# A four-layer graph network: who applies the second and third norm

**Trace summary.** How to read it: one execution, slowest core, us unless ns; L and a number is a source line. 1 busy time by engine, 2 the same in 40 slices (tenths; PEclk the granted TensorE clock), 3 DMA queues, 4 the chain that set the end, 5 groups by cost and what they waited for, 6 DMA issues and landing times.

```text
span 2656.4 us, 42982 instructions
## 1 busy us (share of the span) xinstructions
PE 2131.7 (80%) x12980; PEld 1050.7 (40%) x12980; DVE 1989.8 (75%) x6135; ACT 1218.6 (46%) x1489; POOL 1582.1 (60%) x1608
## 2 busy tenths in 40 slices
PE   2100448898889989898989898998989898989898
PEld 1000226333553256334643355325633463336422
DVE  7533537888888888988888888888898868745663
ACT  3100313267335754366426743575436632572254
POOL 4777777675767576776767576757677676100000
PEclk9999968999999999999999999999999999998999
DMA  5556435844577446834584457745673357210100
GB/s 155 124 66 67 74 68 70 108 74 109 74 107 95 109 76 72 117 93 97 70 108 78 109 74 107 95 109 76 73 115 77 80 50 104 21 48 9 30 20 9
DMA packets 122229, 213.73 MB, mean 80 GB/s; under 512 B 41794, under 2 KB 67524, under 8 KB 121988
## 3 DMA queue, kind: packets, MB, share of 16 engines
q0 software_dynamic: 51200, 104.96, 36.9%
q1 hardware_dynamic: 60036, 70.77, 8.8%
q10 hardware_dynamic: 10752, 35.13, 4.2%
HBM read 176.75 MB, written 8.39 MB: 70 GB/s over the span
## 4 chain that ended last, share of the span: by engine, by line
PE 49%; DVE 17%; issue 12%; POOL 9%; ACT 8%; DMA 2%; ACTq 1%; DVEq 0%; SPq 0%; POOLq 0%
POOL rows L462 9%; PE ps L1713 8%; PE ps L1584 8%; PE ps L1700 7%; PE ps L1676 7%; PE ps L1702 7%; DVE U L879 3%; ACT U L1235 3%; PE ps L1622 3%; PE ps L1624 2%; DVE rows L675 1%; ACT U L1221 1%; ACTq L1215 1%; PE ps L1397 1%; DVE parts L764 1%
## 5 line engine op out<-in xcount | busy, mean ns | idle before, releaser
L462 POOL DMA_INDIRECT rows<-hscr,idx x1600 | 1580.9, 988 | 690.4 <-issue 542.3
L1235 ACT ACTIVATE U<-ps 128x1024 f32<-128x1024 f32 x512 | 521.9, 1024 | 338.7 <-PE ps L1702 323.4
L887 DVE CUSTOM_DVE_ANT_0 junk<-ps,mb 128x512 bf16<-128x512 f32 x768 | 510.8, 691 | 127.8 <-PE ps L1676 117.8
L1700 PE MATMUL ps<-U 99*128 99x512 bf16 x1024 | 390.1, 381 | 10.3 <-ACT U L1221 7.0
L1702 PE MATMUL ps<-mT,identbig 128*128 128x512 fp8e4 x1024 | 388.7, 380 | 0.0
L1676 PE MATMUL ps<-U 96*128 96x512 bf16 x768 | 292.7, 381 | 21.2 <-DVE mxp L887 9.6
L1713 PE MATMUL ps<-U,vaug 128*17 128x512 f32 x2048 | 270.0, 598 | 38.9 <-ACT U L1235 38.2
L1507 PE MATMUL ps<-identb,onesb 128*128 128x512 bf16 (+1 forms) x1224 | 277.2, 364 | 1.8 <-ACT U L1169 1.8
L1584 PEld LDWEIGHTS ps<-haug,U 128*128 128x128 f32 x2048 | 275.7, 209 | 3.7
L1584 PE MATMUL ps<-haug,U 128*128 128x131 f32 x2048 | 277.0, 295 | 0.0
L800 DVE SCALAR_TENSOR_TENSOR U<-U,dcs,ps 128x1024 f32<-128x1024 f32 x128 | 163.4, 1278 | 100.5 <-PE ps L1624 75.6
(11 more groups left out here) (194 smaller groups left out, 2867.9 us busy)
## 6 DMA issues: line engine op xcount, KB each, us to landing
adjk<-in_adj SPq DMA_DIRECT2D x64, 512.0 KB
adjm<-in_adj ACTq DMA_DIRECT2D x64, 512.0 KB, 3.8
rows<-hscr,idx POOLq DMA_INDIRECT x1600
U<-parts SPq DMA_DIRECT2D x720, 32.0 KB
x<-in_x SPq DMA_DIRECT2D x8, 512.0 KB, 4.2
hscr<-hA SPq DMA_DIRECT2D x8, 512.0 KB
out_x<-U SPq DMA_DIRECT2D x8, 512.0 KB
U<-parts ACTq DMA_DIRECT2D x48, 32.0 KB
```

The source lines that it names most:

```text
L462: pool.indirect_dma_start(out=rows[:, t % 2, k * C:(k + 1) * C], out_offset=None, in_=hscr[par][:, :], in_offset=bass.IndirectOffsetOnAxis ...
L887: V.tensor_tensor_reduce(out=junk[:, n * HALF:(n + 1) * HALF], in0=ps[:, MXB + n, :], in1=mb[:, t, n * HALF:(n + 1) * HALF], scale=1.0, sc ...
L1235: A.activation(PT3[:, n % 2, 2 * m:2 * m + 2, :], ps[:, 2 * m:2 * m + 2, :], ACT.Exp).then_inc(p_ready.sem, 1)
L1700: M(o, stackk[0:KS, h, k * P:(k + 1) * P], stackq[0:KS, h, ih * HALF:(ih + 1) * HALF], start=True, stop=False)
```

**Starting point.**

| what | value |
|---|---|
| median of 3 runs | 2657.43 us |
| profiled execution, its own time | 2658.25 us |
| span of the profile | 2656.4 us |
| PE busy | 2131.7 us (80%) |
| DVE busy | 1989.8 us (75%) |
| ACT busy | 1218.6 us (46%) |
| POOL busy | 1582.1 us (60%) |
| chain that ended last | PE 49%, DVE 17%, issue 12%, POOL 9%, ACT 8% |

**Computes.**

```python
def _layernorm(x, axis=-1, eps=1e-05):
    m = jnp.mean(x, axis=axis, keepdims=True)
    v = jnp.var(x, axis=axis, keepdims=True)
    return (x - m) / jnp.sqrt(v + eps)

h = jnp.maximum(_layernorm(x), 0.0)
x = x + _L0_gnn_ref(adj, h, L0_gnn_W, L0_gnn_b)        # max over the first 25 neighbours, then a projection
h = jnp.maximum(_layernorm(x), 0.0)
x = x + _L1_gnn_ref(h, adj, L1_gnn_W, L1_gnn_a)        # additive attention, relu, elu
h = jnp.maximum(_layernorm(x), 0.0)
x = x + _L2_gnn_ref(h, adj, L2_gnn_W, L2_gnn_a)        # additive attention, leaky relu
h = jnp.maximum(_layernorm(x), 0.0)
x = x + _L3_gnn_ref(h, adj, ...)                       # attention with 8 heads
```

**Modification.** VectorE no longer writes tiles 0 to 3 of `xn` for l = 1 and l = 2. ScalarE writes all eight, in the order 0 to 7; it signals `xn_low` behind tile 3 and `xn_ready` behind tile 7. Each evacuation of ScalarE stands behind the eighth tile in its program. Nothing else differs; the arithmetic of a tile is the same scale and bias.

```diff
-            def apply_low(g, l):
-
-                dve.wait_ge(ch_lnB.sem, ch_lnB.of(g, (l + 1) * LN_STEPS))
-                dve.wait_ge(hT_full.sem, hT_full.of(g, 2 * l))
-                for t in range(4):
-                    last = V.tensor_scalar(xn[:, t, :], xB[:, t, :], lnB[:, t, 9:10], lnB[:, t, 11:12], ALU.mult, ALU.add)
-                last.then_inc(xn_low.sem, 1)
...
                 norm_rows_B(g, 1)
-                apply_low(g, 1)
                 beside(reduce_rows, 3)
...
                 norm_rows_B(g, 2)
-                apply_low(g, 2)
                 beside(reduce_rows, 4)
...
-            def apply_B(g, l, tiles):
+            def apply_B(g, l, tiles, done):
 
                 for t in tiles:
                     last = A.activation(xn[:, t, :], (xA if l == 0 else xB)[:, t, :], ACT.Identity,
                                         bias=lnB[:, t, 11:12], scale=lnB[:, t, 9:10])
-                last.then_inc(xn_ready.sem, 1)
+                last.then_inc(done.sem, 1)
...
-                apply_B(g, 0, range(4 * n, 4 * n + 4))
+                apply_B(g, 0, range(4 * n, 4 * n + 4), xn_ready)
 
-            def apply_high(g, l):
+            def apply_all(g, l):
 
                 act.wait_ge(ch_lnB.sem, ch_lnB.of(g, (l + 1) * LN_STEPS))
                 act.wait_ge(hT_full.sem, hT_full.of(g, 2 * l))
-                apply_B(g, l, range(4, T))
+                apply_B(g, l, range(4), xn_low)
+                apply_B(g, l, range(4, T), xn_ready)
...
-                apply_high(g, 1)
+                apply_all(g, 1)
                 relu_T(g, 1)
...
-                apply_high(g, 2)
+                apply_all(g, 2)
                 relu_T(g, 2)
```

**Effect.** The edit cost 0.99% of the run time.

The changed kernel took 2685.66 us (median of 4 runs, 2682.64 to 2687.37), the kernel before 2657.71 us in the same comparison (4 runs). The ratio is 1.0099, with a 95% interval of 1.0085 to 1.0112: about 26 us slower by the ratio, 28 us by the medians.

The account below looks back on a forecast made before the run. The prediction took latency, not an engine's total, to bound the kernel at both norms. Delays of 4.6 + 1.4 + 11.2 = 17 us, less a little absorbed, led to 2674 us, with 2665 to 2692 us to hold 8 times in 10.

Parts of the forecast that it names:

- The four tiles moved to ScalarE: At both norms, four more tiles in line end about 1.6 us later on ScalarE; products delayed 1.4 us, 16 times.
- its 0.8 us of slack: At l = 1, products end 0.8 us before the maxima begin; maxima start about 0.65 us later in seven graphs.
- At the third norm nothing gives the delay back: At l = 2, the split begins behind ScalarE's first copy, so the full delay reaches first scores: 8 times 1.4 us.
- The sum: Over both norms in eight graphs, 4.6 + 1.4 + 11.2 = 17 us slower, less a little that later waits absorb.
- If the clock falls at the other graphs too: TensorE idle around transposes gets a lower clock: up to 1.3 us more each norm, some 35 us in all; one chance in four.
- The other side: VectorE's 16 x 1.12 us = 18 us outweigh the latency; half back would end at 2648 us; faster given 0.04.

**Why the prediction was right on the direction and the range, and low on the time.**

**The main cause.** The change made the kernel 0.99% slower (26 us), in two parts of about equal size. VectorE's four normed tiles now stand in line with ScalarE's four, with the relus behind them, and that delays the products of `hT`. And TensorE, which sits idle longer meanwhile, is granted the lower clock just when it does these products. With eight more filler matmuls (work whose result nobody reads) at each second and third norm, five ahead of the transposes and three between their halves, the profile showed the higher level at 15 of 16 norms, and the changed kernel was 0.51% slower (0.34 to 0.67) than the kernel before; that is the chain, some 13.5 us of 2658. The other 0.48%, some 13 us by the ratios and 11 us by the medians (2685.66 and 2674.72 us), went away with the filler. The five fillers ahead of the transposes gave the kernel before nothing that could be measured (ratio 1.0001, 0.9985 to 1.0018). Runs at the same mean clock agree: at 0.967 four runs of the changed kernel with filler and four of the kernel before had medians 13.5 us apart.

**The four tiles moved to ScalarE cost about 1.6 us in line, and delay the products by 1.4 us.** Right, a little high. Eight tiles took 3.19 us on ScalarE and four had taken 1.65, so 1.54 us more. At the full clock the products of the second norm ended 5.72 us behind ScalarE's first tile, in place of 4.48: 1.24 us later. How much of this comes from the tiles and how much from the first relu, which stands behind the eighth tile in ScalarE's program, was not separated. The Trainium skill, page "ScalarE: Activation LUTs", section "What ACT_TABLE_LOAD costs", gives an ACTIVATE with bias and scale from pointers as 280 + 93 ns and 0.833 ns an element, back-to-back ones overlapping by 93 ns; for 128 elements that makes estimates of 480 ns for one and 387 ns from tile to tile. The trace agrees: one took 480 ns in the median, and four more took 1.54 us.

**At the second norm VectorE first finishes the fold of the next graph's gathered rows; its 0.8 us of slack takes up part of the delay, and 0.65 us arrives at the row maxima.** Right (1.4 less 0.8 is 0.6). At the full clock the maxima started 0.58 us later than in the kernel before (5.86 against 5.28 us behind the first tile).

**At the third norm nothing gives the delay back, so 1.4 us arrives.** This step was mis-sized. At the fourth graph 0.88 us arrived at the first scores of the attention (15.74 against 14.86 us behind ScalarE's first tile); the medians over five graphs are 15.82 and 14.87 us. In the kernel before, VectorE began the split of q and k at 1349.61, only when its fold was done; ScalarE's copy had been there since 1348.76 (1348.07 and 0.69 us). The prediction took the copy for the releaser. There was slack at the third norm as at the second, and the split began only 0.33 us later (5.60 against 5.27 us behind the first tile). But its first three parts then took 2.47 us in place of 2.06, as VectorE now waits for ScalarE's copies between them, and so more than 0.33 us reached the scores.

**The sum.** With the measured sizes: 7 x 0.58 for graphs with a fold (6 would be nearer, as at the first graph other work held VectorE until 11.35 us behind the first tile), about 1.2 for the last graph's second norm, and 8 x 0.88 give an estimated 12.3 us for the chain, where 17 had been forecast and 0.51% (13.5 us) was measured. The chain alone would have ended near 2671 us. The measured time lies in the range because its upper end (2657 and the 35 us of the one chance in four) made room for the lower clock; the chain alone, sized rightly, would have come out below the forecast of 2674 us.

**If the clock falls at the other graphs too, up to 1.3 us more at each norm; one chance in four.** This is the step that failed: the mechanism was named, its chance was set far too low, and its cost was left out of the 17 us. It was not the exception but the rule, at 14 of 16 norms in the profile, against 3 before. At the fourth graph it cost 1.53 us more at the second norm (7.39 against 5.86) and 1.26 us at the third (17.00 against 15.74). The evidence stood in the kernel before: in its last graph TensorE had sat idle 2.57 us ahead of the transposes and the products took 3.24 us; at the third norm of its seventh graph 1.50 us of idle time had gone ahead of products of 3.27 us. The changed kernel has 1.99 us idle, a burst of 0.63 us, and 0.82 us idle again, and that was enough. The kernel before had 1.12 us and then worked on, at the full clock. With seven fewer filler matmuls ahead of each of these transposes and no other change, the kernel before sat idle 2.63 us or more there, its products in the first seven graphs took up to 3.63 us, the clock was lower at 13 of 16 norms, and the kernel ran 0.37% slower (0.21 to 0.53). The Trainium skill, page "TensorE: Matmul & The Clock Gate", section "What's actually happening", says that "the default state is throttled, and activity releases the throttle"; by that rule filler restores the clock and idle time loses it, and both runs agree, save at the three norms where 2.63 us of idle time or more did not lower it.

**The size of the clock's part.** Up to 1.3 us at each norm of the other graphs (14 x 1.3 is 18), on top of 17, came to "some 35 us in all" in the prediction; the whole loss was 26 us. From the trace, 13 norms more at the lower clock than with the filler, at about 1.4 us each, would be an estimated 18 us, and 11 to 13 were measured. The number of norms at the lower clock differs from one profiled execution to the next (10 of 16 in the variant with VectorE's tiles put back, which has the same chain and the same filler as the changed kernel), so one trace does not give it for the timed runs. With the added filler the profiled run was one of the two fastest of six (mean clock 0.971, four others 0.967), so the clock was lower somewhere in most of the others, and no trace shows where. Whether that is where the other few us go was not settled.

**The other side: VectorE's 18 us are worth more than the latency (given a small chance).** That did not come, and it is wrong as a mechanism. With VectorE's four tiles computed again into a scratch tile, the kernel was as slow as without (ratio 1.0096, 1.0072 to 1.0120, against 1.0099), and at a norm with the full clock the maxima started at the same place, 5.91 and 5.92 us behind the first tile. VectorE was 73% busy, but at this step it waits for TensorE.

**What to carry to other kernels.**

Work split over two engines on a serial chain counts by when its last part ends, so moving it onto the less busy engine can lengthen the chain and free nothing but idle time. When a step ahead of matmuls gets longer, add the new idle times of TensorE to the sum: look in the trace of the kernel before for any place where it sat idle that long, read its clock and the matmuls' length there, and take that as the likely case. Filler matmuls are sized to one wait; when the wait changes they have to be sized again.

**What the runs showed of the hardware.**

The clock fell after idle times that were broken by work. 1.99 us idle, 0.63 us of transposes and 0.82 us idle led to transposes of 1.11 us for 0.66 and products of 3.10 us for 1.98, with a mean granted clock of 0.79 over the 8 us. 0.91 and 0.17 us of idle time at the same places, the rest filled, left it at 1.00. And the same code at the same kind of step did not always fare alike: in the changed kernel the seventh graph kept the full clock at both norms, with the second norm's idle time like that of the others (1.66 and 0.82 us).

A run's time goes with its mean granted clock. The same kernel, before the change, took 2653.94 us in a run at 0.972 and 2668.48 us in one at 0.962; this spread of 0.5% is as large as either part of what the change cost, so small differences are compared at the same clock.
